# Combine stage of a routed feed-forward layer: groups of two tiles, sixteen row buffers, and a share of the final norm on GpSimd

### What is the reference?

```python
def _layernorm(x, axis=-1, eps=1e-05):
    m = jnp.mean(x, axis=axis, keepdims=True)
    v = jnp.var(x, axis=axis, keepdims=True)
    return (x - m) / jnp.sqrt(v + eps)

def _L0_ffn_ref(x, gate_w, w1, b1, ln1_g, ln1_b, w2, b2, ln_g, ln_b):
    ...
    gates = jax.nn.softmax(xf @ gate_w, axis=-1)
    topw, topi = jax.lax.top_k(gates, K)              # K = 2 of E = 8
    topw = topw / jnp.sum(topw, axis=-1, keepdims=True)
    combine = jnp.sum(topw[:, :, None] * jax.nn.one_hot(topi, E, dtype=xf.dtype), axis=1)
    h = jnp.einsum('td,edh->teh', xf, w1) + b1
    h = _ln(h, ln1_g, ln1_b)
    h = jax.nn.gelu(h, approximate=False)
    y = jnp.einsum('teh,ehd->ted', h, w2) + b2
    out = jnp.einsum('ted,te->td', y, combine)
    out = _ln(out + xf, ln_g, ln_b)
    return out.reshape(shape)

x = x + _L0_attn_ref(_layernorm(x), ...)
x = x + _L0_xattn_ref(_layernorm(x), ctx_768, mask_BxS2_bf1, ...)
x = x + _L0_ffn_ref(_layernorm(x), ...)
```

### What was edited?

- The four buffers of `y` become sixteen, one for each tile, in the memory that held `w1`. SyncE has up to eight loads under way.
- The products of `f` for the first eight tiles are issued ahead of the products of `y`, six of them ahead of the wait for the last results of the experts.
- VectorE works in groups of two tiles, with the last two tiles alone. The statistics of a group are followed by the first step (subtract the mean, times `ln_g`) of the group before, then by the group's variance, then by the second step (times `rstd`, plus `xr`) of the group before.
- For tiles 1, 3, 5, 7, 9 and 11 VectorE only subtracts the mean and multiplies by `rstd`; POOL multiplies by `ln_g` and adds `xr`.
- POOL takes the variance to the power -1/2; the square root on ScalarE and the reciprocal on VectorE are gone.
- SyncE issues the stores instead of ScalarE, after its last load and in order of tiles.

```diff
@@ -1768,15 +1768,16 @@
         hT = sb("hT", [P, 2, KH, P])
         gbn = sb("gbn", [P, 2, 2, KH])
         ys = sb("ys", [P, 2, D])
-        y = sb("y", [P, 4, 2, D])
+        numbers_f = sb("numbers", [P, PICKS * SLOTS])
         spread = sb("spread", [P, 4, 2, P])
 
         acc = fT[:, :, :].rearrange("p k n -> p (k n)").rearrange("p (t d) -> p t d", t=T)
 
-        acc_2d, y_2d = fT[:, :, :].rearrange("p k n -> p (k n)"), y[:, :, :, :].rearrange("p a k d -> p (a k d)")
+        acc_2d = fT[:, :, :].rearrange("p k n -> p (k n)")
         at_lane = acc_2d[:, 0:PICKS * P // 2].bitcast(BF16).rearrange("p (n l) -> p n l", n=PICKS)
         at_tile = acc_2d[:, PICKS * P // 2:PICKS * P // 2 + PICKS * SLOTS].rearrange("p (n s) -> p n s", n=PICKS)
-        numbers = y_2d[:, 0:PICKS * SLOTS].bitcast(BF16).rearrange("p (n s) -> p n s", n=PICKS)
+        numbers = numbers_f[:, :].bitcast(BF16).rearrange("p (n s) -> p n s", n=PICKS)
+        y = w1_sb.rearrange("p e k h -> p (e k h)").rearrange("p (t k d) -> p t k d", t=T, k=2)
 
         pX = [ps("pX0", [P, 512]), ps("pX1", [P, 512])]
         pH = [ps("pH0", [P, 512]), ps("pH1", [P, 512])]
@@ -1804,6 +1805,14 @@
 
         OWN_TILE = 2
         ROUNDS = SLOTS // 4
+        y_loads = [(s, 0) for s in y_in] + [(s_gate, 16), (s_w2, 16 * KH), (s_par, 48), (s_ln, 32)]
+        GROUPS = [(t, t + 1) for t in range(0, T - 2, 2)] + [(T - 2,), (T - 1,)]
+
+        BY_POOL = range(1, T - 4, 2)
+
+        def y_loaded(eng, t):
+            s, held = y_loads[t % 8]
+            eng.wait_ge(s, held + 16 * (t // 8 + 1))
 
         def at(i, j):
 
@@ -1856,11 +1865,20 @@
                 sp.wait_ge(f_stored, 16 * B)
                 for par in range(2):
                     sp.wait_ge(y_out[par], 16 * used_by(par))
+                for s, held in y_loads[4:]:
+                    sp.wait_ge(s, held)
                 for t in range(T):
-                    if t >= 4:
-                        wait(sp, a_done, t - 3)
-                    sp.dma_start(y[:, t % 4], y_rows[2 * P * t:2 * P * t + 2 * P, :].rearrange("(p k) d -> p k d", k=2)
-                                 ).then_inc(y_in[t % 4], 16)
+                    if t >= 8:
+                        y_loaded(sp, t - 8)
+                    sp.dma_start(y[:, t], y_rows[2 * P * t:2 * P * t + 2 * P, :].rearrange("(p k) d -> p k d", k=2)
+                                 ).then_inc(y_loads[t % 8][0], 16)
+                for t in range(T):
+                    if t in BY_POOL:
+                        sp.wait_ge(xr_ready, 2 * BY_POOL.index(t) + 3)
+                    else:
+                        sp.wait_ge(o_ready, t + 1 - sum(u < t for u in BY_POOL))
+                    sp.dma_start(out[t // TB, P * (t % TB):P * (t % TB) + P, :], acc[:, t, :]).then_inc(o_out, 16)
+                sp.wait_ge(o_out, 16 * T)
 
             @block.gpsimd
             def _(pool):
@@ -1927,6 +1945,18 @@
                     scatter(ROUNDS - 1, j)
                 for j in range(4):
                     pool.wait_ge(xs_in[j], 16 * ROUNDS)
+                for n, group in enumerate(GROUPS):
+                    wait(pool, a_stats, n + 1)
+                    a, z = group[0], group[-1] + 1
+                    nc.gpsimd.tensor_tensor(rstd[:, a:z], rstd[:, a:z], half[:, :].broadcast_to([P, z - a]), ALU.pow
+                                            ).then_inc(a_std, 1)
+                    for t in GROUPS[n - 1] if n else ():
+                        if t in BY_POOL:
+                            steps = 2 * BY_POOL.index(t) + 2
+                            wait(pool, a_used, t + 1)
+                            nc.gpsimd.tensor_tensor(acc[:, t, :], acc[:, t, :], lng[:, :], ALU.mult).then_inc(xr_ready, 1)
+                            wait(pool, xr_ready, steps)
+                            nc.gpsimd.tensor_tensor(acc[:, t, :], acc[:, t, :], xr[:, t, :], ALU.add).then_inc(xr_ready, 1)
 
             @block.tensor
             def _(pe):
@@ -2025,15 +2055,22 @@
                 down(*LAST, expert_of(*LAST))
 
 
+                def f_product(t):
+                    pe.matmul(pC[t % 8], ident[:, :], f[:, t, :], start=True, stop=False)
+
+                for t in range(6):
+                    f_product(t)
                 for par in range(2):
                     pe.wait_ge(y_ready[par], used_by(par))
+                    f_product(6 + par)
                 for t in range(T):
-                    wait(pe, a_used, t - 7)
-                    pe.matmul(pC[t % 8], ident[:, :], f[:, t, :], start=True, stop=False)
+                    if t >= 8:
+                        wait(pe, a_used, t - 7)
+                        f_product(t)
                     pe.wait_ge(spread_ready, t + 1)
-                    wait(pe, y_in[t % 4], 16 * (t // 4 + 1))
+                    y_loaded(pe, t)
                     for k in range(2):
-                        ins = pe.matmul(pC[t % 8], spread[:, t % 4, k, :], y[:, t % 4, k, :],
+                        ins = pe.matmul(pC[t % 8], spread[:, t % 4, k, :], y[:, t, k, :],
                                         start=False, stop=(k == 1))
                     ins.then_inc(a_done, 1)
 
@@ -2090,23 +2127,8 @@
                                                    scale=top[:, k, t:t + 1])
                     ins.then_inc(spread_ready, 1)
 
-                def store(t):
-                    act.wait_ge(o_ready, t + 1)
-                    act.dma_start(out[t // TB, P * (t % TB):P * (t % TB) + P, :], acc[:, t, :]).then_inc(o_out, 16)
-
-                for t in range(4):
+                for t in range(T):
                     spread_weights(t)
-                for n in range(T // 4):
-                    for t in range(4 * n + 4, min(4 * n + 8, T)):
-                        spread_weights(t)
-                    act.wait_ge(a_stats, n + 1)
-                    nc.scalar.activation(rstd[:, 4 * n:4 * n + 4], rstd[:, 4 * n:4 * n + 4], ACT.Sqrt).then_inc(a_std, 1)
-                    if n:
-                        for t in range(4 * n - 4, 4 * n):
-                            store(t)
-                for t in range(T - 4, T):
-                    store(t)
-                act.wait_ge(o_out, 16 * T)
 
             @block.vector
             def _(dve):
@@ -2303,34 +2325,43 @@
                 dve.wait_ge(xr_ready, 1)
                 own = Chain(dve, s_dve, before + OWN_TILE * USED)
 
-                def statistics(n):
-                    for t in range(4 * n, 4 * n + 4):
+                def scaled(t):
+                    nc.vector.scalar_tensor_tensor(acc[:, t, :], pC[t % 8], mv[:, t, 0:1], lng[:, :],
+                                                   ALU.subtract, ALU.mult).then_inc(a_used, 1)
+
+                def added(t):
+                    wait(dve, a_used, t + 1)
+                    nc.vector.scalar_tensor_tensor(acc[:, t, :], acc[:, t, :], rstd[:, t:t + 1], xr[:, t, :],
+                                                   ALU.mult, ALU.add).then_inc(o_ready, 1)
+
+                for n, group in enumerate(GROUPS):
+                    older = GROUPS[n - 1] if n else ()
+                    a, z = group[0], group[-1] + 1
+                    for t in group:
                         wait(dve, a_done, t + 1)
                         own.did(nc.vector.bn_stats(stats[:, t, :], pC[t % 8]))
+                    for t in older:
+                        if t in BY_POOL:
+                            wait(dve, a_std, n)
+                            nc.vector.tensor_scalar(acc[:, t, :], pC[t % 8], mv[:, t, 0:1], rstd[:, t:t + 1],
+                                                    ALU.subtract, ALU.mult).then_inc(a_used, 1)
+                        else:
+                            scaled(t)
                     own.wait()
-                    for t in range(4 * n, 4 * n + 4):
+                    for t in group:
                         own.did(nc.vector.bn_aggr(mv[:, t, :], stats[:, t, :]))
                     own.wait()
-                    nc.vector.tensor_scalar(rstd[:, 4 * n:4 * n + 4], mv[:, 4 * n:4 * n + 4, 1], LN_EPS, None, ALU.add
-                                            ).then_inc(a_stats, 1)
-
-                def finish(n):
-                    wait(dve, a_std, n + 1)
-                    own.did(nc.vector.reciprocal(rstd[:, 4 * n:4 * n + 4], rstd[:, 4 * n:4 * n + 4]))
-                    for t in range(4 * n, 4 * n + 4):
-                        nc.vector.scalar_tensor_tensor(acc[:, t, :], pC[t % 8], mv[:, t, 0:1], lng[:, :],
-                                                       ALU.subtract, ALU.mult).then_inc(a_used, 1)
-                    own.wait()
-                    for t in range(4 * n, 4 * n + 4):
-                        wait(dve, a_used, t + 1)
-                        nc.vector.scalar_tensor_tensor(acc[:, t, :], acc[:, t, :], rstd[:, t:t + 1], xr[:, t, :],
-                                                       ALU.mult, ALU.add).then_inc(o_ready, 1)
-
-                for n in range(T // 4):
```

(15 more changed lines are left out.)

### What did one profiled run look like?

The page is one execution under the profiler, slowest core; times in us unless marked ns, Lnnn a source line. Parts: engine busy times, 40 slices in busy tenths (PEclk is TensorE's granted clock), DMA queues, the critical chain, the costliest instruction groups (busy, mean ns, idle before and its releaser), DMA issues. The chain is left out here.

```text
span 1334.4 us, 19467 instructions
## 1 busy us (share of the span) xinstructions
PE 1205.2 (90%) x6678; PEld 733.6 (55%) x6679; DVE 977.9 (73%) x1756; ACT 625.8 (47%) x1172; POOL 315.0 (24%) x260
## 2 busy tenths in 40 slices
PE   6699999999999999879999999999999734999976
PEld 4477777877787778633333343334333322666654
DVE  3788868877887787677788768877887266677746
ACT  4333333333333333227677767766778521444432
POOL 1422245223422222112101200120000013566640
PEclk9899999999999999989999999999999966999999
DMA  7000024000400000014800750262220070111125
GB/s 258 6 1 1 1 64 84 1 1 1 74 1 1 0 1 1 1 54 76 165 2 7 134 103 0 52 122 48 88 102 1 0 230 20 56 62 64 61 81 158
DMA packets 61744, 72.86 MB, mean 55 GB/s; under 512 B 14320, under 2 KB 53232, under 8 KB 61024
## 3 DMA queue, kind: packets, MB, share of 16 engines
q1 hardware_dynamic: 53456, 57.23, 18.5%
q0 software_dynamic: 3792, 10.36, 2.5%
q10 hardware_dynamic: 4416, 4.20, 0.9%
HBM read 52.73 MB, written 18.78 MB: 54 GB/s over the span
## 5 line engine op out<-in xcount | busy, mean ns | idle before, releaser
L1486 ACT ACTIVATE pt<-pR 128x512 f32<-128x512 f32 x512 | 287.9, 600 | 102.2 <-PE pR L1373 96.0
L1581 DVE TENSOR_REDUCE neg_max<-pS 128x1 f32<-128x1024 f32 x240 | 288.0, 1220 | 63.7 <-PE pS L1351 62.1
L1373 PE MATMUL pR<-qs,ks 100*128 100x512 bf16 x512 | 187.9, 386 | 3.8 <-DVE qs L1556 2.4
L1351 PE MATMUL pS<-ks,qs 100*128 100x512 bf16 x480 | 144.9, 384 | 8.0 <-DVE neg_max L1581 6.4
L1385 PE MATMUL b_pO<-pt,b_v 128*32 128x512 f32 x1024 | 138.0, 611 | 2.3 <-ACT pt L1486 1.8
L1373 PEld LDWEIGHTS pR<-qs,ks 100*128 100x128 bf16 x512 | 49.3, 98 | 150.0 <-ACT pt L1486 44.8
L382 PE MATMUL pP<-w_feat,a_xT 128*128 128x512 f32 x256 | 122.6, 603 | 2.0 <-ACT a_xT L620 1.2
L268 POOL TENSOR_TENSOR kf<-kf,fsum 128x2048 f32<-128x2048 f32 x16 | 57.9, 3621 | 219.8 <-DVE fsum L772 219.8
L268 POOL TENSOR_TENSOR qs<-qs,fsum 128x2048 f32<-128x2048 f32 x16 | 58.8, 3673 | 150.6 <-DVE fsum L772 150.6
L440 PE MATMUL pO<-v,am 128*128 128x96 f32 x512 | 91.2, 275 | 0.0
L639 ACT COPY qfT<-pT 128x512 f32<-128x512 f32 x64 | 37.0, 579 | 108.9 <-PE pT L408 108.9
(11 more groups left out here) (318 smaller groups left out, 2190.7 us busy)
## 6 DMA issues: line engine op xcount, KB each, us to landing
ks<-k_scr SPq DMA_DIRECT2D x8, 768.0 KB
qs<-q_scr SPq DMA_DIRECT2D x24, 256.0 KB
k_scr<-parts SPq DMA_DIRECT2D x18, 256.0 KB, 2.7
ks<-k_scr SPq DMA_DIRECT2D x8, 512.0 KB
ks<-in_L_ffn_w_dram SPq DMA_DIRECT2D x2, 2048.0 KB, 11.5
ks<-in_L_ffn_w_dram SPq DMA_DIRECT2D x4, 1024.0 KB, 11.1
c_y<-y_rows SPq DMA_DIRECT2D x16, 256.0 KB, 3.0
cx<-in_ctx_dram SPq DMA_DIRECT2D x3, 768.0 KB, 12.3
```

The source lines that it names most:

```text
L1351: ins = pe.matmul(pS1[:, slot, 512 * half:512 * half + 512], qs[0:KR, bass.ds(par, 1), h, P * t:P * t + P].rearrange("r a n -> r (a n)"), ...
L1373: pe.matmul(ring[bank], ks[0:KR, bass.ds(par, 1), h, P * j:P * j + P].rearrange("r a n -> r (a n)"), qs[0:KR, bass.ds(par, 1), h, :].rearr ...
L1486: nc.scalar.activation(pt[:, j % 2, i, :], ring[bank], ACT.Exp).then_inc(exp_done, 1)
L1581: nc.vector.tensor_reduce(neg_max[:, hg % 2, u // G, u % G:u % G + 1], pS1[:, u % 2, :], AX_X, ALU.max, negate=True).then_inc(max_done, 1)
```

### What were the times without the change?

| what | value |
|---|---|
| time, median of 3 runs | 1338.6 us (1337.72 to 1340.4) |
| time of the profiled execution | 1336.14 us |
| its span, mean granted TensorE clock | 1334.4 us, 0.968 |
| busy share PE, DVE, ACT, POOL | 90%, 73%, 47%, 24% |
| first load of `y` issued | 1295.38 us from the span's start |
| first product of `y` on PE | 1298.06 us |
| last operation of DVE ends | about 1331.9 us |

### What was expected?

VectorE was taken to bound the combine stage: 18.7 us of tiles plus 2.7 us of waits from 1301.7 us, then a 2.4 us store, 8.9 us less; 0.6 us was taken back, giving 1330.2 us, 8 in 10 between 1327.2 and 1333.6.

### Did it help?

The edit hardly moved the run time (-0.4%).

Over 20 runs of each kernel the time fell from 1340.22 us (1336.14 to 1343.48) to 1334.39 us (1329.19 to 1338.77). The ratio is 0.996, with a 95% interval of 0.9948 to 0.9971: faster by 5.4 us, between 3.9 and 7.0. The forecast was 8.4 us less and a time of 1330.2 us.

What follows compares the result with a forecast made beforehand.

Steps and rivals of the forecast that it cites:

- the allowance of 0.6 us: Combine stage: 0.6 us taken back from the 8.9 us gain for waits on POOL (GpSimd).
- VectorE sets the pace from the first pair on: Combine stage: VectorE limits from the first pair, near 1301.7 us, and ends near 1323 us.
- The sum: VectorE's combine work: 16 x 1.32 - 6 x 0.41 = 18.7 us, plus 2.7 us for nine groups' waits.
- The store takes 2.4 us behind VectorE's last result: End of the span: 2.4 us for the store after VectorE, ending near 1325.5 us instead of 1334.4 us.
- GpSimd is the doubtful part: Combine stage: 0.65 us per 256-column operation, 0.56 us per one-column power, about 2.5 us a group, as much as VectorE.
- TensorE starts at clock 0.50 as before: Start of the combine stage: PE at clock 0.50, so the first pair is in its banks near 1301.7 us.
- 1.5 us more are saved if the early products keep it up: Wait for the rows: early products of `f` may keep PE's clock up, saving some 1.5 us more.
- The strongest case for slower: Combine stage: POOL operations over twice the estimate beside DVE, 4.3 us a group, 1342 us; slower by over 0.2%: chance 0.02.

### Why was the prediction wrong?

The main cause of the shortfall is GpSimd's closing drain. At the end of the block each engine has a closing instruction, the drain, which ends only behind its last operation, and then all engines meet; GpSimd's drain took 7.4 us in the kernel before and 7.3 us in the changed one. Before, it was hidden at the start of the combine stage, since GpSimd was done there. The change gives GpSimd the powers of all groups, the last of them 0.8 us before VectorE's last operation, and so puts the drain behind everything: the last store had landed at 1330.5 us, the drain ended at 1334.8 us and the span at 1335.0 us. With the powers of the last three groups moved to ScalarE and VectorE, and all else kept, the combine stage, counted from its first load, shrank from 32.85 to 29.33 us and the kernel took 1327.91 us against 1333.42 us. With one memset of 0.10 us on GpSimd, put behind VectorE's last result in the kernel before, the kernel took 1345.74 us against 1339.71 us.

In numbers, from the first load: 8.9 us less the allowance of 0.6 us were forecast, which puts VectorE's end at 28.2 us and the span's end 2.4 us behind it. VectorE ended at 27.56 us, 0.6 us sooner, and the span 6.2 us behind it, 3.8 us later. So the stage gained 5.2 us, from 39.0 to 33.8 us. Of the 4.2 us between the forecast of 1330.2 us and the measured 1334.39 us another 1.6 us are no matter of the change: the forecast started from 1338.6 us, the median of three runs, and the kernel before took 1340.22 us over twenty.

Step by step:

- *VectorE sets the pace from the first pair on and ends at about 1323 us of the old span, 27.6 us after the first load.* It ended at 27.56 us, though TensorE kept it waiting once more, 0.43 us ahead of the fourth tile. The sum held, its terms did not one by one. I counted 1.32 us a tile, 0.41 us spared on GpSimd's tiles and 0.3 us of waits a group, which makes 2.53 us for two tiles; it was 2.48 us, with no waits for data. But 0.23 us of these are one small operation of VectorE that ended only with GpSimd's addition, so VectorE alone would have needed about 2.25 us (an estimate, 2.48 - 0.23). GpSimd went from operation to operation without idle time in the same 2.48 us, and TensorE took 2.59 us for two tiles and stayed just ahead. Three engines were nearly level, and that 2.53 us came so close is in part luck.
- *The store takes 2.4 us behind VectorE's last result, and then the span ends.* This is the step that failed. Not for the store: in the kernel before it was seen landed 2.1 us behind VectorE's last result, now after 1.7 us. But the end is where the last of five engines arrives, and I looked only at those on the chain of the kernel before. The term missing from the sum is the wait between the landing of the last store and the end: 4.5 us, of which the kernel before had 0.4. A drain of 7.4 us stood in the trace of the kernel before, at the closing line of the block, and I did not look there.
- *GpSimd is the doubtful part: 0.65 us for an operation of 256 columns, about 2.5 us a group.* It took 0.73 us for each, and 0.87 us for most powers of two columns, against 0.56 us that I had read for one column; a group took it 2.48 us, the same as VectorE. The total came out because the gaps between its operations were shorter than I had allowed. It held VectorE back by the 0.23 us a group named above. I had taken 0.6 us for it, and I priced it by its operations alone. What cost the time was how late its last one came.
- *TensorE starts at clock 0.50 as before; 1.5 us more are saved if the early products keep it up.* Both happened. The changed kernel was traced twice: the first products ran at 0.50 in the first trace and at 1.00 in the second, whose stage was 0.9 us shorter, not 1.5.
- *The strongest case for slower was GpSimd's operations at twice the estimate.* The operations of 256 columns were 12% above it. The risk was named on the right engine and for the wrong reason.

Without the drain the span would end about 0.4 us behind the landing of the last store, as it did before (1334.0 and 1334.4 us). By this estimate the stage would be 29.3 + 0.4 = 29.7 us in the first trace and the gain 39.0 - 29.7 = 9.3 us, where the sum had 8.9 us before the allowance for waits.

That a drain waits for work under way is in line with the Trainium skill, "PSUM — Partial Sum Buffer", section "Engine vs sequencer instructions": a drain waits until its engine is wholly idle. Here it ended 6.5 us behind the end of GpSimd's last operation (1334.8 - 1328.2 us), although nothing of GpSimd's was left in the trace. What it does in that time these runs do not show.

The Trainium skill, "SBUF — State Buffer", section "Who interferes with whom", says that VectorE and GpSimd share a pair of SBUF ports as an exclusive lock, and that a VectorE operation with two inputs in SBUF contends for it with a GpSimd operation that reads SBUF. The trace agrees for VectorE's second step, which reads both its tiles from SBUF: a pair of them beside an addition of GpSimd took 1.42 us, with GpSimd idle 0.88 us. Timeline of the kernel after, one period and that pair:

```profile
1315.07 0.72 POOL L1959 TENSOR_TENSOR c_fT<-c_fT,xr 128x256 f32<-128x256 f32 x1
1315.16 0.23 DVE L2352 BATCH_NORM_AGGREGATE c_mv<-stats 128x2 f32<-128x6 f32 x2
...
1315.42 0.40 DVE L2354 TENSOR_SCALAR c_rstd<-c_mv 128x2 f32<-128x2 f32 x1
...
1315.74 0.47 DVE L2334 SCALAR_TENSOR_TENSOR c_fT<-c_fT,c_rstd,xr 128x256 f32<-128x256 f32 x1
1315.90 0.87 POOL L1951 TENSOR_TENSOR c_rstd<-c_rstd,c_half 128x2 f32<-128x2 f32 x1
...
1324.97 1.42 DVE L2334 SCALAR_TENSOR_TENSOR c_fT<-c_fT,c_rstd,xr 128x256 f32<-128x256 f32 x2
1324.98 0.72 POOL L1959 TENSOR_TENSOR c_fT<-c_fT,xr 128x256 f32<-128x256 f32 x1
```

VectorE's operation on two columns has one input in SBUF, so it is no case of two inputs. It takes 0.40 us and ends with GpSimd's addition, at 1315.8 us, and so it does in all five periods like this one; with GpSimd idle it took 0.17 us. GpSimd's power, which starts while VectorE's second step runs, takes 0.87 us, with VectorE idle 0.73 us. For VectorE each such case costs 0.2 to 0.5 us, and in sum that is still less than what GpSimd takes over: with no work on GpSimd in this stage VectorE needed 20.8 us instead of 19.6 and 19.5 us from the fourth tile's statistics to its last result.

### What carries over to other kernels?

The end of a block is the latest of all engines' closing drains, and an engine that is off the chain may have a long one. Look up, in the trace of the kernel before and for the same block, how long that engine's drain lasts behind the end of its last operation, and ask whether the change puts it last. In this block late work on GpSimd, even of 0.10 us, exposed 6.5 us of drain; work that GpSimd had done 5.9 us ahead of SyncE's end still held the end by 0.7 us, and work done before the stage began held nothing. A gap behind the last store with no engine busy is the sign, and the engine named by the wait need not be the one that came last.

### What did the runs show of the hardware?

- GpSimd's drain at the end of the expert block ended 6.5 to 6.6 us behind GpSimd's last operation wherever that operation stood: behind the last scatter in the kernel before (1300.4 - 1293.9 us), behind the last power in the changed kernel (1334.8 - 1328.2), behind the last addition where the late powers were moved away (1325.1 - 1318.5), and behind the lone memset (1343.9 - 1337.4). The longer times of 7.3 and 7.4 us include the end of the operation ahead. It is no remainder of transfers just issued: the lone memset came 38 us after the last scatter.
- It differs by block. In the kernel before, the drain row took 3.7 us at the end of the first block and 1.3 us at the end of the second, but nearly all of that is GpSimd's last operation, which had just begun. Behind its end there were 0.1 us in both (541.2 - 541.1 and 895.5 - 895.4), not 6.5. The expert block is the one with indirect DMAs from GpSimd. Whether they are the reason was not tried. Drain and last operation of the first block, then of the second:

```profile
L199 POOLq DRAIN  x1: 3727/3727/3727, 537.5 to 537.5; - x1
```

```profile
537.50 3.62 POOL L268 TENSOR_TENSOR qs<-qs,fsum 128x2048 f32<-128x2048 f32 x1 [12.07 <-DVE fsum L772]
```

```profile
L1155 POOLq DRAIN  x1: 1291/1291/1291, 894.2 to 894.2; - x1
```

```profile
894.23 1.18 POOL L1262 TENSOR_TENSOR parts<-rest,parts 128x512 bf16<-128x512 f32 x1
```

- The same kernel, with the same gap of about 2.4 us in TensorE's work ahead of the first rows, ran the first products at a granted clock of 0.50 in one execution and of 1.00 in the other. That was worth 0.9 us of the stage. With nothing on GpSimd and a gap of 2.56 us, a third trace had the first products at 1.00 and then, with TensorE busy, 0.50 (0.76 in the mean from 1300 to 1302 us, 0.50 from 1302 to 1304 us).
